# Adaptive layer norm network on eight cores: normalisation, window attention and routing joined in one stage

## The chip, the cores and the metric

The kernel runs on the 8 cores of one Trainium2 chip, in two groups of four (dies). Each core has its own engines: TensorE (PE in the rows; PEld is its weight load), VectorE (DVE), ScalarE (ACT), GpSimd (POOL) and SyncE (SP), which issues DMAs. The cores share nothing that this case touches; each works on its own rows of the batch. The metric is the device time of the slowest core, in microseconds (us).

## The reference, cut to what matters

Two layers are computed; the change lies in the first one's second half, a "light plus routed" block. With x of 1024 tokens by 256 features on a core:

```
h  = layernorm(x) * (1 + cb) + sb                 # normalisation
xn = h / norm(h) * 16 * gamma                     # rmsnorm
q, k, v = xn @ wq, xn @ wkv                       # 8 heads of 64, windows of 128 tokens
light = softmax(q k^T / 8) v @ wo                 # inside each window of 128
s = h @ routing_token                             # raw scores, two routers (256 and 512 tokens chosen)
50 x:  a = log k - logsumexp(s + b);  b = -relu(s + a)
scores = exp(s + a + b);  top_k(scores)           # threshold and places of the chosen tokens
x = x + gb * (light + heavy attention of the chosen tokens)
```

The 50 rounds on s are a chain: each needs the sum of the one before over all tokens.

## The kernel before

Activations lie with features on the 128 partitions and tokens along the free dimension, in float32. `build` calls stages one after another; each ends with a barrier, and in each the engines have a written-out order of instructions with semaphores between them. What concerns us runs in this order: `causal_stage`, `norm_stage` with `route=True` (tag n1), `route_and_light_stage` (tag li), `routed_stage`.

`norm_stage` treats the 1024 tokens as two halves of 512. TensorE multiplies by a matrix of ones to get mean and variance (L271, L276), VectorE centres and scales, TensorE forms the raw scores `p_rt` (L282) and the sum of squares `p_nn` (L286), ScalarE turns the latter into `r2`, 1/norm, by Ln and Exp (L308, L311), and VectorE writes `Y = h * r2` (L339). The raw scores go to DRAM.

`route_and_light_stage` reads the raw scores back as `S`, 16 values on each of 128 partitions (L932), and walks over 8 windows of 128 tokens. GpSimd multiplies a window of `Y` by gamma (`gx`, L949); TensorE projects it to q, k (L971, 128 columns at a time) and v (L990), forms scores (L1001), transposes the probabilities (L1010), multiplies by v (L1020) and by wo (L1031). ScalarE does the exponentials (L1117) and copies; VectorE does the maxima (L1237), the division (L1242, L1244), the copies of keys and transposed probabilities and the final addition to X (L1252). Projections of window i+1 stand between the parts of window i.

The routing chain is dealt out among this work as 62 steps, 9 places in a window: 49 of kind "descend" (VectorE `mn` with its sum, L1155; TensorE product with a block matrix to `p_r`, L959), of which every seventh moves a reference point (four small VectorE operations, two exponentials, L1185 to L1198); "level" (Ln, two small operations, Exp; L1099 to L1101); 8 of kind "digit", which search the threshold four bits at a time among the final scores (L1169 to L1176, TensorE L962); and 4 of kind "end" (places of the chosen tokens). The places go to DRAM and back and are transposed at the very end (L1082), and two copies (L1295, L1296) close the stage.

## Time and profile before

| | |
|---|---|
| median of 3 runs | 912.42 us (908.55 to 913.4) |
| the profiled execution's own time | 911.53 us |
| its span, first to last instruction, slowest core (core 2) | 909.6 us |
| spans of the other cores | 899.6 to 906.4 us |
| mean granted TensorE clock of core 2 | 0.878 |
| PE, DVE, ACT, POOL busy, share of the span | 80%, 51%, 39%, 11% |
| the two stages concerned | 273.0 to 442.8 us |

The granted clock is 1.0 at 2.4 GHz and 0.5 at 1.2 GHz; a value between is a mixture over the stretch. A busy share is a mean over stages with different limits, so the stage is read from its own stretch.

### The profile page before, as it was taken

The numbers are of one execution on the slowest core, as the hardware profiler recorded it, in microseconds if no ns is written. First come the engines' busy times: TensorE is split into PE (matmuls) and PEld (weight loads), VectorE is DVE, ScalarE is ACT, GpSimd is POOL, SyncE is SP. The second block draws the span as 40 slices with busy tenths as digits, with TensorE's granted clock in tenths as the row PEclk, the third lists the DMA queues.
The fourth block names the chain that finished last, engine by engine and source line by source line (L and its number), as shares of the span: only waits on it lengthen the run. The fifth ranks groups of instructions, "written<-read, shape, count | busy, mean of one in ns | idle before, by whom it ended". The sixth has DMA issues, their size and how long they took to land. (4 is left out here: it accounts for less than half of the span.)

```text
span 909.6 us, 11507 instructions; the slowest of 8 cores (899.6 to 909.6 us)
## 1 busy us (share of the span) xinstructions
PE 725.0 (80%) x3936; PEld 436.5 (48%) x3936; DVE 459.6 (51%) x1305; ACT 354.5 (39%) x805; POOL 95.8 (11%) x99
## 2 busy tenths in 40 slices
PE   4785679999887598987898782849798699889697
PEld 2353223343332477775554541323476475367374
DVE  0554958887324355566403736336685224677132
ACT  1330025556724333342113314234675332676241
POOL 0006000000000000000000000304331002432000
PEclk9885569999998799988599896969899699989799
DMA  8266990000004000000100004405000000000000
GB/s 206 85 201 111 160 212 2 2 2 2 2 0 139 1 1 1 1 1 3 47 1 0 1 1 119 142 3 194 1 1 2 0 1 1 1 1 2 1 0 30
DMA packets 29083, 38.23 MB, mean 42 GB/s; under 512 B 4648, under 2 KB 19368, under 8 KB 29024
## 3 DMA queue, kind: packets, MB, share of 16 engines
q1 hardware_dynamic: 28928, 37.38, 16.3%
q8 instruction: 32, 0.52, 0.3%
q14 instruction: 27, 0.22, 0.1%
q10 hardware_dynamic: 96, 0.10, 0.0%
HBM read 31.45 MB, written 5.92 MB: 41 GB/s over the span
## 5 line engine op out<-in xcount | busy, mean ns | idle before, releaser
L774 ACT ACTIVATE ca_pt<-ca_p_s 128x512 f32<-128x512 f32 (+3 forms) x192 | 79.3, 496 | 99.0 <-PE ca_p_s L678 82.0
L659 PE MATMUL ca_p<-ca_ks,ca_qs 96*128 96x512 bf16 (+3 forms) x152 | 52.8, 372 | 17.1 <-DVE ca_mp L791 6.2
L791 DVE CUSTOM_DVE_ANT_0 ca_p<-ca_p,g_band 128x256 f32<-128x256 f32 (+3 forms) x98 | 47.2, 511 | 13.8 <-PE ca_p L659 11.3
L675 PE MATMUL ca_p_s<-ca_qs,ca_ks 99*128 99x512 bf16 (+3 forms) x192 | 52.2, 342 | 2.4 <-DMA ca_qs<-ca_mt 2.2
L1589 ACT ACTIVATE g_Y<-g_X,lo_nm,lo_rn 128x256 f32<-128x256 f32 x80 | 46.9, 591 | 0.0
L659 PEld LDWEIGHTS ca_p<-ca_ks,ca_qs 96*128 96x128 bf16 x152 | 14.5, 101 | 60.4 <-DVE ca_mp L791 27.4
L687 PE MATMUL ca_p_o<-ca_pt,ca_vg 128*32 128x512 f32 (+3 forms) x384 | 42.4, 515 | 1.2 <-DVE ca_osb L817 0.6
L794 DVE TENSOR_REDUCE ca_mp<-ca_p 128x1 f32<-128x512 f32 x54 | 35.4, 682 | 11.1 <-PE ca_p L659 10.8
L2295 DVE SCALAR_TENSOR_TENSOR ml_hh<-ml_p_a,g_ml_vec,ml_ge 128x320 f32<-128x320 f32 x24 | 13.2, 551 | 51.5 <-ACT ml_ge L2261 51.5
L1477 PE MATMUL lo_p_s<-lo_kt,lo_qt 64*128 64x256 f32 x160 | 25.8, 447 | 13.1 <-DVE lo_nm L1718 8.7
L2261 ACT ACTIVATE ml_ge<-ml_p_g,g_ml_vec 128x320 f32<-128x320 f32 x24 | 12.7, 527 | 54.1 <-PE ml_p_g L2225 54.1
L2225 PE MATMUL ml_p_a<-ml_hn,g_ml_w 128*128 128x320 f32 x96 | 32.0, 458 | 0.0
L1709 DVE CUSTOM_DVE_ANT_0 g_X<-lo_p_s,g_mask 128x256 f32<-128x256 f32 x80 | 29.0, 418 | 5.7 <-PE lo_p_s L1477 5.7
L2225 PE MATMUL ml_p_g<-ml_hn,g_ml_w 128*128 128x320 f32 x96 | 31.4, 452 | 0.0
L1428 PE MATMUL lo_p_t<-g_lo_wk,g_YL 128*128 128x512 f32 x44 | 23.4, 663 | 9.2 <-PEq L96 9.2
L675 PEld LDWEIGHTS ca_p_s<-ca_qs,ca_ks 99*128 99x128 bf16 x192 | 19.3, 101 | 18.8 <-ACT ca_pt L774 7.4
L971 PE MATMUL li_p_q<-li_gx,g_li_wq 128*128 128x128 f32 x128 | 21.3, 321 | 8.1 <-POOL li_gx L949 8.1
L1445 PE MATMUL lo_p_t<-g_ident,g_Y 128*128 128x128 f32 x160 | 26.8, 296 | 1.1 <-POOL g_Y L1398 1.0
L1117 ACT ACTIVATE li_pr<-li_p_s,li_nm 128x128 f32<-128x128 f32 x64 | 22.4, 370 | 12.9 <-DVE li_nm L1237 12.8
L1398 POOL TENSOR_TENSOR g_Y<-g_Y,lo_sm 128x512 f32<-128x512 f32 x20 | 20.8, 1038 | 62.9 <-DVE lo_sm L1722 62.9
L678 PE MATMUL ca_p_s<-g_mkq,g_idb 128*128 128x128 bf16 x128 | 26.6, 230 | 0.0
L2233 PE MATMUL ml_p_w<-ml_hh,g_ml_w 128*128 128x320 f32 x96 | 26.5, 432 | 0.0
(347 smaller groups left out, 1575.0 us busy)
## 6 DMA issues: line engine op xcount, KB each, us to landing
part_dram<-sp_part SPq DMA_DIRECT2D x12, 256.0 KB, 2.7
g_ml_w<-in_mlp_w_dram SPq DMA_DIRECT2D x2, 1536.0 KB, 14.4
ca_qs<-part_dram SPq DMA_DIRECT2D x18, 128.0 KB, 11.5
ca_ks<-part_dram SPq DMA_DIRECT2D x18, 128.0 KB, 12.3
v_dram<-sp_v SPq DMA_DIRECT2D x2, 1024.0 KB, 5.0
g_wmod<-in_wmod_dram SPq DMA_DIRECT2D x1, 1536.0 KB, 14.7
ca_vg<-v_dram SPq DMA_DIRECT2D x3, 512.0 KB, 16.6
g_ml_w<-in_mlp_w_dram SPq DMA_DIRECT2D x2, 768.0 KB, 14.9
```

What stands on the lines that cost most here:

```text
L659: pe.matmul(bank[:, 0:c1 - c0], qs[r][0:R0, j, t * P:(t + 1) * P], ks[r][0:R0, j, c0:c1], start=True, stop=True).then_inc(s_s1, 1)
L675: ins = pe.matmul(p_s[j][:, c0:512], ks[u][0:R0 + 3, j, kt * P:(kt + 1) * P], qs[u][0:R0 + 3, j, n * 512 + c0:(n + 1) * 512], start=True, ...
L678: ins = pe.matmul(p_s[j][:, c0:c0 + P], idb[:, :], mkq[:, :], start=False, stop=True)
L687: pe.matmul(p_o[32 * j:32 * j + 32, c0:512], vg[u][:, kt, j, :], pt[:, st % 2, j, c0:512], start=(kt == 0), stop=(kt == 4 * n + 3), tile_p ...
L774: act.activation(pt[:, st % 2, j, c0:512], p_s[j][:, c0:512], ACT.Exp).then_inc(s_ex, 1)
L791: dve.tensor_tensor_reduce(bank[:, 0:c1 - c0], bank[:, 0:c1 - c0], band[:, 512 - (c1 - c0):512], 1.0, -3.0e38, ALU.add, ALU.max, mp[:, t, ...
L794: dve.tensor_reduce(mp[:, t, c, j:j + 1], bank[:, 0:c1 - c0], AX_X, ALU.max).then_inc(s_mx[n % 2], 1)
L1445: ins = pe.transpose(bank[:, m * P:(m + 1) * P], x[:, m * P:(m + 1) * P], g["ident"][:, :])
L1589: act.activation(pr[:, R % 2, e, mi, :], sc[:, R % 2, e, mi, :], ACT.Exp, bias=nm[:, R % 2, e, mi:mi + 1], scale=rn[:, at_q(a) + h:at_q(a) ...
L1709: dve.tensor_tensor_reduce(sc[:, R % 2, e, mi, :], p_s[e][:, mi * KW:(mi + 1) * KW], mk, 1.0, -3.0e38, ALU.add, ALU.max, mx[:, R % 2, e, m ...
L2225: ins = pe.matmul(pp[m % 2][:, :], w1[:, k, x, m * P:(m + 1) * P], hn[:, k, :], start=(k == 0), stop=(k == DK - 1))
L2233: ins = pe.matmul(p_w[n][:, :], w2[:, k, n * P:(n + 1) * P], hh[:, k, :], start=(k == 0), stop=(k == FM - 1))
```

## The change

The two stages become one, `light_stage`, with the same arithmetic of normalisation and attention in another order, and a different way to the threshold:

- The projections of all tokens come first: 24 groups of 512 columns (q, k, v of the first 512 tokens, then of the second). q and k are projected from `h`, before the division by the norm, and multiplied by `r2` as VectorE takes them out of PSUM. `Y = h * r2` moves from VectorE to GpSimd and serves v. The first two groups stand among the normalisation's own products.
- Gamma is multiplied into the weights (six GpSimd operations of 128x512 in `causal_stage`, between two of its copies `rqe`) instead of into each window.
- The 8 windows follow without projections. Two windows are in flight: scores of window i+2, exponentials of i+1, values of i-1; the product with wo takes two windows (256 columns) at once.
- The routing chain has 54 steps: the 8 digits are no longer steps of their own. They search among the raw scores (`Z`) in parts that hang on every fifth group of "descend" steps. 23 steps lie among groups 9 to 23, then 5 to a window.
- The reference point moves every 13 steps in place of 7, and starts 25 lower.
- The weights of the next stages are fetched after the raw scores came back, not at the start.

Core of the diff:

```diff
-PER_REF = 7
+PER_REF = 13
+REF_SHIFT = 25.0
...
                 for n in range(2 * NR):
+                    if n == 2 * NR - 3:
+                        fetched(pool, s_ahead, g["causal_ahead"])
+                        for w in (g["li_wq"], g["li_wk"], g["li_wv"]):
+                            for k in range(DK):
+                                pool.tensor_tensor(w[:, k, :], w[:, k, :], g["li_gam"][:, k:k + 1].to_broadcast([P, HID]), ALU.mult)\
...
+        NG, PER_BLOCK = 24, 12
+        BANKS = (6, 2, 3, 4, 0, 1, 6, 2, 3, 4, 0, 1) + (5, 6, 4) * 4
...
+        steps = [("descend", n) for n in range(N_DESC)] + [("level", 0)] + [("end", n) for n in range(4)]
+        places = [("group", x, y) for x in range(9, NG) for y in ((0, 1) if x % 2 else (1,))]
+        places += [("window", x, y) for x in range(NW) for y in range(5)]
...
+                    if kind == "q":
+                        dve.scalar_tensor_tensor(qt[:, n, tok[b]], bank[BANKS[x]][:, :], float(DH) ** -0.5, r2[b][:, :], ALU.mult, ALU.mult)\
...
                 for i in range(NW):
-                    n, more = i + 1, i + 1 < NW
-                    if more:
-                        project_q(n, (0, 1))
-                    route(at(i, 0))
...
                     transposes(i, 0)
+                    route(at("window", i, 0))
+                    if i + 2 < NW:
+                        scores(i + 2)
+                    route(at("window", i, 1))
                     transposes(i, 1)
+                    route(at("window", i, 2))
+                    if i:
+                        values(i - 1)
+                    route(at("window", i, 3))
+                    if i >= 3:
+                        output((i - 3) // 2, (i - 3) % 2)
+                    route(at("window", i, 4))
```

TensorE at the start of the stretch, before (`n_` is the normalisation, `li_` the window stage; the branch rows are the border of the two):

```order
L271 MATMUL n_p_mean<-g_X,g_ones 128x512 x4
L276 MATMUL n_p_var<-n_sq,g_ones 128x512 x4
L282 MATMUL n_p_rt<-n_h,g_rtok 2x512 x2
L286 MATMUL n_p_nn<-n_hs,g_ones 128x512 x2
L282 MATMUL n_p_rt<-n_h,g_rtok 2x512 x2
L286 MATMUL n_p_nn<-n_hs,g_ones 128x512 x2
L256 UNCONDITIONAL_BRANCH
L953 UNCONDITIONAL_BRANCH
L971 MATMUL li_p_q<-li_gx,g_li_wq 128x128 x8
```

The same place of TensorE after (`li_b` are the PSUM banks of the joined stage):

```order
L1049 MATMUL li_b<-g_X,g_ones 128x512 x4
L948 MATMUL li_b<-li_sq,g_ones 128x512 x4
L954 MATMUL li_b<-li_h,g_rtok 2x512 x2
L985 MATMUL li_b<-li_h,g_li_wq 128x512 x2
L961 MATMUL li_b<-li_hs,g_ones 128x512 x2
L954 MATMUL li_b<-li_h,g_rtok 2x512 x2
L985 MATMUL li_b<-li_h,g_li_wq 128x512 x2
L961 MATMUL li_b<-li_hs,g_ones 128x512 x2
L985 MATMUL li_b<-li_h,g_li_wq 128x512 x4
L985 MATMUL li_b<-li_h,g_li_wk 128x512 x6
```

Group products of 512 columns now stand between and directly behind the normalisation's, where there was a stage border.

TensorE in one early window, before:

```order
L971 MATMUL li_p_k<-li_gx,g_li_wk 128x128 x4
L959 MATMUL li_p_r<-li_tot,g_li_blkk 128x1
L1010 MATMUL li_p_t<-g_ident,li_pr 128x128 x4
L990 MATMUL li_p_v<-g_li_wv,li_gx 128x512
L959 MATMUL li_p_r<-li_tot,g_li_blkk 128x1
L990 MATMUL li_p_v<-g_li_wv,li_gx 128x512
L1020 MATMUL li_p_o<-li_pt,li_v 64x128 x8
L959 MATMUL li_p_r<-li_tot,g_li_blkk 128x1
L1001 MATMUL li_p_s<-li_kt,li_qt 128x128 x8
```

One window of TensorE after (window 1), whole:

```order
L1026 MATMUL li_b<-g_ident,li_pr 128x128 x4
L999 MATMUL li_p_r<-li_num,g_li_blkr 128x16
L1000 MATMUL li_p_r<-li_tot,g_li_blkk 128x1
L1017 MATMUL li_b<-li_kt,li_qt 128x128 x8
L1000 MATMUL li_p_r<-li_tot,g_li_blkk 128x1
L1026 MATMUL li_b<-g_ident,li_pr 128x128 x4
L1000 MATMUL li_p_r<-li_tot,g_li_blkk 128x1
L1035 MATMUL li_b<-li_pt,li_v 64x128 x8
L1000 MATMUL li_p_r<-li_tot,g_li_blkk 128x1 x2
```

The projections between the steps are gone; the last two steps follow each other with nothing between in windows 1 and 2, and with half an output product from window 3 on.

VectorE in a window before, from the addition of the window ahead to the copy of the keys (`mn` is the descend step):

```order
L1252 SCALAR_TENSOR_TENSOR g_X<-li_p_v,g_MOD,g_X 128x128 x2
L1242 RECIPROCAL li_sm<-li_sm 128x4
L1244 TENSOR_TENSOR li_pr<-li_pr,li_sm 128x512
L1155 TENSOR_SCALAR li_mn,li_tot<-li_E,li_p_r 128x16
L1242 RECIPROCAL li_sm<-li_sm 128x4
L1244 TENSOR_TENSOR li_pr<-li_pr,li_sm 128x512
L1155 TENSOR_SCALAR li_mn,li_tot<-li_E,li_p_r 128x16
L1281 COPY li_pt<-li_p_t 128x512
L1155 TENSOR_SCALAR li_mn,li_tot<-li_E,li_p_r 128x16
L1233 COPY li_kt<-li_p_k 128x512
```

VectorE in a window after (transposed probabilities copied, maxima of window i+2, division of window i+1; `hit`, `thr`, `C`, `cmp`, `num` are the search):

```order
L1376 COPY li_pt<-li_b 128x512
L1244 SCALAR_TENSOR_TENSOR li_hit<-li_p_r,li_tgt,li_C 128x16
L1262 TENSOR_SCALAR li_mn,li_tot<-li_E,li_p_r 128x16
L1246 TENSOR_REDUCE li_thr<-li_hit 128x1
L1342 TENSOR_REDUCE li_nm<-li_b 128x4
L1262 TENSOR_SCALAR li_mn,li_tot<-li_E,li_p_r 128x16
L1342 TENSOR_REDUCE li_nm<-li_b 128x4
L1347 RECIPROCAL li_sm<-li_sm 128x4
L1349 TENSOR_TENSOR li_pr<-li_pr,li_sm 128x512
L1262 TENSOR_SCALAR li_mn,li_tot<-li_E,li_p_r 128x16
L1237 TENSOR_TENSOR li_C<-li_thr,g_li_cand 128x16
L1238 TENSOR_TENSOR li_cmp<-li_Z,li_C 128x256
```

The parts of the search stand between the descend steps, and the key copy of before is gone from here to the groups.

## Rows read from the trace of the kernel before

**Rows 1.** The page: its span and the granted clock by slices.

```profile
span 909.6 us, 11507 instructions; the slowest of 8 cores (899.6 to 909.6 us)
...
PEclk9885569999998799988599896969899699989799
```

**Rows 2.** Stretches: length, busy us by engine (instructions), granted clock, DMA share, GB/s.

```profile
273.00:303.70 30.70, 17.55 (x32) 5.16 (x32) 12.49 (x20) 14.47 (x16) 0.00 (x0) 0.81 0.33 103
303.70:316.00 12.30, 10.70 (x64) 8.37 (x64) 3.06 (x10) 2.48 (x3) 1.67 (x6) 0.78 0.01 1
316.00:396.00 80.00, 71.03 (x596) 60.78 (x598) 42.79 (x187) 33.21 (x133) 3.76 (x10) 0.98 0.01 1
396.00:442.80 46.80, 35.14 (x218) 28.96 (x218) 23.71 (x78) 12.31 (x44) 0.75 (x2) 0.70 0.01 2
```

**Rows 3.** Timeline, normalisation and before it: start, length, engine, operation, [idle before].

```profile
260.20 10.46 PE L752 MATMUL ca_p_s<-g_OA,g_wo 128*128 128x512 f32 x24
...
286.48 3.57 PE L282 MATMUL n_p_rt<-n_h,g_rtok 128*2 128x512 f32 x4 [5.29 <-DVE n_h L327]
...
294.68 1.98 PE L286 MATMUL n_p_nn<-n_hs,g_ones 128*128 128x512 f32 x4
...
299.37 1.33 ACT L311 ACTIVATE n_r<-n_l,g_bias 128x512 f32<-128x512 f32 x2
```

**Rows 4.** Timeline, TensorE in windows 1 and 2 at full clock.

```profile
332.99 1.14 PE L971 MATMUL li_p_q<-li_gx,g_li_wq 128*128 128x128 f32 x8
...
333.96 0.28 PE L959 MATMUL li_p_r<-li_tot,g_li_blkk 128*128 128x1 f32 x2
...
334.10 1.14 PE L971 MATMUL li_p_q<-li_gx,g_li_wq 128*128 128x128 f32 x8
...
340.35 1.09 PE L1020 MATMUL li_p_o<-li_pt,li_v 128*64 128x128 f32 x16
...
343.21 1.16 PE L1001 MATMUL li_p_s<-li_kt,li_qt 64*128 64x128 f32 x16
```

**Rows 5.** Timeline, VectorE: the first reference point and its step; two steps in a row.

```profile
315.58 0.14 DVE L1185 TENSOR_SCALAR li_dl<-g_li_rc 128x1 f32<-128x1 f32 x1
...
317.07 0.23 DVE L1155 TENSOR_SCALAR_CACHE_REDUCE li_mn<-li_E,li_w 128x16 f32<-128x16 f32 x1
...
331.34 0.23 DVE L1155 TENSOR_SCALAR_CACHE_REDUCE li_mn<-li_E,li_w 128x16 f32<-128x16 f32 x1
...
332.09 0.23 DVE L1155 TENSOR_SCALAR_CACHE_REDUCE li_mn<-li_E,li_p_r 128x16 f32<-128x16 f32 x1
```

**Rows 6.** Timeline, exponentials of half a window and its division.

```profile
316.69 0.35 ACT L1117 ACTIVATE li_pr<-li_p_s,li_nm 128x128 f32<-128x128 f32 x1
...
318.20 0.18 DVE L1242 RECIPROCAL li_sm<-li_sm 128x4 f32<-128x4 f32 x1 [0.90 <-ACT li_pr L1117]
...
318.42 0.69 DVE L1244 TENSOR_TENSOR li_pr<-li_pr,li_sm 128x512 f32<-128x512 f32 x1
```

**Rows 7.** Timeline, the level step and the first two digits' starts.

```profile
394.90 1.28 ACT L1099 ACT_TABLE_LOAD   x1
...
397.68 0.22 ACT L1101 ACTIVATE li_sc<-li_t 128x16 f32<-128x16 f32 x1
...
398.00 0.18 DVE L1169 TENSOR_TENSOR li_C<-li_thr,g_li_cand 128x16 int32<-128x16 int32 x1 [1.12 <-ACT li_sc L1101]
...
400.12 0.17 DVE L1169 TENSOR_TENSOR li_C<-li_thr,g_li_cand 128x16 int32<-128x16 int32 x1
```

**Rows 8.** Timeline, the last window at the lower clock and the stage's last copy.

```profile
434.24 1.97 PE L1020 MATMUL li_p_o<-li_pt,li_v 128*64 128x128 f32 x16 [0.69 <-ACT li_pt L1135]
...
436.93 3.79 PE L1031 MATMUL li_p_v<-li_os,g_li_wo 128*128 128x128 f32 x16 [0.72 <-ACT li_os L1141]
...
442.64 0.17 DVE L1296 COPY g_FAC<-li_p_r 128x16 f32<-128x16 f32 x1
```

**Rows 9.** Two stretches of six us in the digits, columns as in rows 2.

```profile
412.00:418.00 6.00, 3.15 (x24) 2.77 (x24) 4.54 (x16) 0.40 (x1) 0.00 (x0) 1.00 0.00 0
419.00:425.00 6.00, 6.00 (x22) 3.46 (x24) 1.89 (x8) 1.19 (x2) 0.00 (x0) 0.50 0.00 0
```

**Rows 10.** Timeline: GpSimd in the causal stage, and VectorE beside GpSimd in a later stage.

```profile
235.46 0.64 POOL L643 COPY ca_rqe<-ca_rq 128x512 f32<-128x512 f32 x1 [20.20 <-DVE ca_rq L821]
...
807.01 1.04 POOL L1398 TENSOR_TENSOR g_Y<-g_Y,lo_sm 128x512 f32<-128x512 f32 x1 [1.43 <-DVE lo_sm L1722]
807.02 1.57 DVE L1727 TENSOR_TENSOR g_Y<-g_Y,lo_sm 128x512 f32<-128x512 f32 x1
```

More of the change, by code:

```diff
@@ L931, in _ @@
             def _(sp):
-                sp.dma_start(S[:, :], g["s_dram"].rearrange("r (a c) -> (r a) c", c=CH)).then_inc(s_rload, 16)
+                for i in two:
+                    sp.wait_ge(s_sst, i + 1)
+                    sp.dma_start(g["s_dram"][:, tok[i]], srow[i][:, :]).then_inc(s_sout, 16)
+                sp.wait_ge(s_sout, 32)
+                sp.dma_start(S[:, 0:CH], g["s_dram"].rearrange("r (a c) -> (r a) c", c=CH)).then_inc(s_rload, 16)
+                fetch(sp, s_ahead, ahead)
                 sp.wait_ge(s_fin, 1)
@@ L1018, in values @@
                         for e in range(2):
[L1019 to L1029 removed]
+                            x = 2 * m + e
@@ new lines, in output @@
+                    ins.then_inc(s_wo, 1)
+                for i in two:
+                    for k in range(DK):
+                        ins = pe.matmul(p_mean[i][:, :], g["ones"][:, :], X[:, k, tok[i]], start=(k == 0), stop=(k == DK - 1))
+                    ins.then_inc(s_mean, 1)
+                for i in two:
+                    variance(i)
+                raw_scores(0)
+                for x in range(NG):
+                    group(x)
+                    if x < 2:
+                        squares(x)
+                    if x == 0:
+                        raw_scores(1)
+                    if x == 6:
+                        pe.wait_ge(s_start, 1)
+                        pe.matmul(p_r[0:1, 0:P], mx[:, :], g["ident"][:, :], start=True, stop=True).then_inc(s_startp, 1)
+                    if x == 7:
+                        pe.wait_ge(s_start, 3)
+                        pe.wait_ge(s_ini, 2)
+                        pe.matmul(p_r[:, 0:1], rowr[:, :], one[0:1, 0:1], start=True, stop=True).then_inc(s_startp, 1)
+                    route(at("group", x, 1))
+                    if x in (13, 15):
+                        scores(x // 2 - 6)
@@ L1078, in _ @@
+                values(NW - 1)
+                output(2, 1)
+                for n in range(2):
+                    output(3, n)
                 pe.wait_ge(s_ld, 32)
-                pe.wait_ge(s_fin, 1)
                 for n, src in enumerate((slots, fs)):
@@ L1293, in _ @@
-                add(NW - 1)
+                for x in range(NG):
+                    if x in (6, 7, 8):
+                        start(x - 6)
+                    route(at("group", x, 0))
+                    if x:
+                        evacuate(x - 1)
+                    route(at("group", x, 1))
+                    if x in (15, 17):
+                        for e in two:
+                            maxima(x // 2 - 7, e)
+                    if x in (21, 23):
+                        normalise(0, x // 2 - 10)
@@ L1294, in _ @@
+                for j in (2, 3):
+                    add(j)
                 dve.wait_ge(s_turned, 1)
```

563 lines of the change are left out of this document (295 added, 268 removed).

## The prediction

> **What bounds the kernel now.** I read the page first, for the span and the clock row [rows 1]: the change touches slices 12 to 19 of 40, and the clock row dips to 5 and 6 in several of them. Then the stretches [rows 2], where the reader is to see four different limits. The normalisation (273.0 to 303.7, 30.7 us) has TensorE busy for 17.5 us only: it is a chain over engines. The start of the window stage (12.3 us) runs at a mean clock of 0.78, because TensorE stood idle before it. In the 80 us from 316 to 396 TensorE is busy for 71.0 at a clock of 0.98: TensorE is the bound there, with projections filling its gaps. From 396 to 442.8 (46.8 us; level, digits, last windows) the clock is 0.70 and TensorE is busy 35.1 us, much of it slow. The digits are a chain: one costs 2.12 us from its first operation to the next one's [rows 7], and six us of them keep TensorE busy for 3.15 at full clock, after which the clock falls and the same engine is busy for 6 of 6 us at 0.50 [rows 9]. So what can be won is the 43 us outside of the 80, and what can be lost is the filling of the gaps within it.
>
> **Prices.** At 2.4 GHz: a float32 product of 512 columns is two instructions, 24 instructions took 10.46 us, 0.436 each [rows 3], so a group (2 k x 2) is 1.74. Eight instructions of 128 columns and one step start 1.11 us apart [rows 4], so 0.111 an instruction: the 16 of a window's q cost 1.78, four windows' 7.1 against 4 x 1.74 = 7.0. The wide form saves next to nothing. A step's product costs 0.22 by the same rows. Values 1.09, scores 1.16 [rows 4]. At 1.2 GHz values cost 1.97 and 16 instructions of the output product 3.79 [rows 8], so nearly twice. From one descend operation to the next is 0.75 at least [rows 5]; the first reference point takes 317.07 - 315.58 = 1.5 us to its descend operation [rows 5]. Four exponentials take from 316.69 to 318.20, 1.5 us, and a division 0.9 from the reciprocal to its end at 319.11 [rows 6].
>
> **Normalisation and groups.** Up to 286.5 nothing changes: the clock is low there and one raw-score pair takes 3.57 [rows 3]. Two groups (about 2.9 while the clock rises, then 1.74) go between the products, which end at 299.7 in place of 294.68 + 1.98 = 296.7 [rows 3], so r2 comes 3.1 us later, at 303.8. In exchange TensorE never stops: 22 more groups from 299.7 are 38.3 us. On top come 23 steps and 5 search sums (28 x 0.22 = 6.2), two score sets (2.3) and the two start products (0.5): 347.0. Waits: in odd groups VectorE has only one 512-column product (0.87 us) between two steps, but must take a bank out of PSUM (0.7) and do a search part (0.3 to 0.7) in between; I count about 0.3 us in three such places, 0.9. The reference point at step 0 waits 0.5; that at step 13 has one product as its cover and waits 1.7. Sum 3.1, first window at 350.1, with all projections and 23 of the 54 steps done.
>
> **Five windows with steps.** One window after, at full clock, counted from the transposes: VectorE copies them (0.7), step; scores end at 2.2; maxima; step 2 at 3.2; values at 3.4 to 4.5; ScalarE then copies the sums (0.6) and only behind this does the second four exponentials (5.2 to 6.7), VectorE divides (to 7.6) and does the last step, whose product is out at 8.15. Behind that in-order wait stand the last step and the next window's transposes: this chain is the period, not TensorE's work, which is 4.4 us (6.1 with output from window 3 on). Window 0 has no values but a reference point (9.2), 1 and 2 take 8.15, 3 has the other reference point (10.2), 4 an addition (8.7): 44.4. With the array at 1.2 GHz the same count gives 10.5, 11.2, 11.2, 11.8 and 12.4: 57.1. Which clock holds? TensorE busy 3.3 of 9.2 us and 4.4 of 8.15 is like the first line of rows 9, which was followed by the lower clock; at the lower clock the first 7.6 of 11.2 us are unbroken work, like its second line, behind which the clock was back. I take an alternation: 9.2, 9.5, 9.5, 10.4, 8.9 = 47.5.
>
> **Rest.** The window with the level step: the level takes from 394.90 to 398.0, 3.1 us [rows 7], and stands alone in VectorE's and ScalarE's order: 11.2 high, 14 low, I take 12. The last two windows and the tail (values, three output pairs behind additions, 2 us of slot transposes, which TensorE does at the very end as before): 21.2 high, 31 low; dense from its ninth us on, so 26. Stage end: 350.1 + 47.5 + 12 + 26 = 435.6, against 442.8 [rows 8]: 7.2 us less.
>
> **Small terms.** The six gamma products of 128x512 are 1.04 us each by a like operation [rows 10], 6.2 us behind the fifth `rqe` copy; GpSimd waits 20.2 us before the sixth [rows 10], so its own delay is hidden. But a VectorE operation with two SBUF inputs, 0.69 us alone [rows 6], took 1.57 when it started 0.01 us after a GpSimd operation [rows 10]. The causal stage has three small ones of this kind near that place: 0 to 3 us, I take 0.5. The later fetch of weights costs nothing: they are needed after 435. The digits no longer run alone: this is inside the counts.
> The Trainium skill (SBUF — State Buffer, section "SBUF: two separate sides") says that GpSimd and such a VectorE operation take a shared port pair in turns, whole instructions at a time. By that rule the moved `Y` products (1.04 each, four) would not hold up the evacuations beside them, which have one input in PSUM, and the sum stays; a reading of the row as general slowing would add up to 3 us there.
>
> Against the profiled execution's own 911.53: 911.5 - 7.2 + 0.5 = 904.8. The median is 0.9 above that execution, so I say 905.
>
> **Rivals.**
> (a) The clock stays high through the windows: 350.1 + 44.4 + 11.2 + 21.2 = 426.9, 15.9 us less, 896. For it: one window at 0.98 mean clock has gaps of 1.5 us. Against: rows 9.
> (b) The clock stays low: 350.1 + 57.1 + 14 + 31 = 452.2, 9.4 us more, 921, slower than before. The place is windows 0 to 6, where projections no longer fill TensorE's gaps. It decides once the mean clock there is under about 0.67 (between 426.9 and 452.2, the break-even 442.8 lies six tenths of the way to the low count). For it: the stretch 396 to 442.8 had 0.70 with a like share of work [rows 2]. Against: the unbroken 7.6 us.
> The Trainium skill (TensorE: Matmul & The Clock Gate, section "HAM oscillation — how this bites in real kernels") speaks for it: bursts of matmuls with idle time between them each begin at half rate. As a mechanism of this kernel that is the low count above, 921; how often it strikes is what rows 9 leave open.
> (c) VectorE's order is the bound: it has 7.4 us of work per window with the search in it (copy 0.7, two maxima 1.4, two divisions 1.8, five steps 1.6, search 1.6, reference 0.3) and waits for products in between. One more us in each of the first seven windows eats the gain: 442.6, 912. For it: five short waits in a row, each of 0.75. Against: the wait for the exponentials (1.9 us) takes up the largest parts.
> (d) The change does not take the start away, since evacuations wait for r2 (303.8) and seven banks are all that TensorE can fill ahead: six groups are then done and the seventh is free at 304.6, while TensorE comes at 306.6. I give that little.
>
> **Chances.** Forecast (902 to 909): 0.45. (a) 0.17. (c), and others that leave the time within 0.5%: 0.22. (b) 0.14. Rest 0.02. A measurement of this kernel can tell about 0.5%, 4.6 us. Faster by more: 0.17 + 0.43 of the forecast's 0.45 = 0.60; same 0.25; slower 0.15. Range: from (a), 896, to where (b) has begun, 917.
>
> **What would show it.** TensorE without a gap over 1 us from 286 to 349 except at one reference point, first transposes near 350; clock 0.95 or more there. Window periods between 8 and 11.5 with the clock going up and down; the second four exponentials behind the sums' copy, VectorE's reciprocal waiting for them. No time of its own for digits. Stage end near 436. Wrong if the first transposes come after 356 (groups held by VectorE), or if windows take over 11 at a clock near 0.5, or under 8.5 at 1.0. The rest of the program should be unchanged within 1 us, but for the clock at which the next stage starts.

## The result and the profile after

The changed kernel takes **897.8 us** (median of 4 runs, three of them 896.66 to 898.15; the kernel before, beside it, 912.3, median of 4). The ratio is **0.984**, 95% interval 0.982 to 0.987: 14.4 us faster, where 7.4 were forecast. The profiled execution took 896.66. In some executions of any kernel several cores show a lower granted clock and take longer (one of the changed kernel's four took 985.06 and counts in no ratio); in the first and third of the three later sets of runs nearly all did, those of the kernel before too (926 to 1003 and 935 to 948), so these sets are read by the stage, on cores whose attention tail takes its usual 14.4 to 15.3 us.

Page of the changed kernel, span and granted clock by slices, as [rows 1]:

```profile
span 894.9 us, 10969 instructions; the slowest of 8 cores (889.4 to 894.9 us)
...
PEclk9895579999998999579899896969899699989799
```

Slices counted from 0, of 22.4 us. Slice 13 (normalisation and the start) reads 9 where it read 7; slices 17 to 19, which read 8 8 5, now read 7 9 8; and slice 16 is new as a low one, 5 where it was 9. The page is of core 7, where windows 0 to 4 lie in slices 15 to 17. All following rows are of core 2, where this stage starts at the same time in both kernels (the last operation that reads `rqe` ends at 260.1 before, 260.2 after). Five stretches that answer to [rows 2]: normalisation, start of the groups, groups with steps, windows 0 to 4, level to end.

```profile
273.00:299.70 26.70, 20.21 (x38) 6.52 (x39) 9.29 (x15) 11.12 (x12) 0.15 (x2) 0.87 0.00 1
299.70:314.80 15.10, 15.10 (x38) 6.25 (x36) 7.61 (x20) 3.85 (x7) 4.97 (x4) 1.00 0.66 209
314.80:350.80 36.00, 33.96 (x145) 18.97 (x144) 20.54 (x93) 7.76 (x29) 0.00 (x0) 1.00 0.00 1
350.80:400.60 49.80, 38.10 (x260) 33.56 (x261) 29.64 (x117) 21.03 (x100) 0.00 (x0) 0.69 0.00 1
400.60:430.80 30.20, 22.55 (x178) 17.80 (x177) 12.58 (x40) 11.28 (x36) 0.00 (x0) 1.00 0.01 2
```

157.8 us in place of 169.8. TensorE's busy time fell by 4.5 only (134.4 to 129.9, at other clocks than before); the rest of the 12 us is idle time that went. From 299.7 to 350.8 TensorE is busy for 49.1 of 51.1 us at clock 1.0, which [rows 2] had only for 316 to 396. The whole loss against that sits in the fourth row: windows 0 to 4 at a mean clock of 0.69.

Averages over the eight cores, from the end of the last operation that reads `rqe` (the causal stage's attention ends there) to the first transposes of the attention weights and on to the `SLOT` copy: before 59.8 + 123.5 = 183.3 us, after 90.8 + 80.5 = 171.3. The mean span of the eight cores fell by 12.3 us (904.6 to 892.3): 12.0 in this stage, 1.2 in the next (from the `SLOT` copy to the last product of the routed stage 95.6 to 94.4), and 0.9 given back elsewhere. The slowest core's time fell by 14.9 in these two executions; the 2.6 between lie in the spread of the cores, not in the change. The prediction named a cause for the next stage's share, its clock at the start. The first 12 us of the routed stage on core 2, before and after, columns as above:

```profile
442.80:454.80 12.00, 10.34 (x27) 5.93 (x28) 8.62 (x24) 2.39 (x4) 0.00 (x0) 0.60 0.32 88
```

```profile
430.90:442.90 12.00, 10.23 (x32) 6.03 (x33) 8.64 (x24) 2.36 (x4) 0.00 (x0) 0.86 0.27 87
```

The same work at clock 0.86 instead of 0.60, behind a tail at full clock instead of one at 0.54. That link is not shown for all cores: the tail is at 1.00 on seven of eight now, but the first 12 us behind it stand at 0.72 on five of the eight, and cores 5 and 7 gained nothing there (95.7).

**Normalisation and groups.** Timeline of core 2 after (start, length, engine, operation), against [rows 3] and [rows 5]:

```profile
288.72 3.32 PE L954 MATMUL li_b<-li_h,g_rtok 128*2 128x512 f32 x4 [5.29 <-DVE li_h L1195]
291.97 1.98 PE L985 MATMUL li_b<-li_h,g_li_wq 128*128 128x512 f32 x4
...
299.23 1.88 PE L961 MATMUL li_b<-li_hs,g_ones 128*128 128x512 f32 x4
...
303.82 1.34 ACT L1119 ACTIVATE li_r<-li_l,g_bias 128x512 f32<-128x512 f32 x2
...
314.80 0.23 DVE L1262 TENSOR_SCALAR_CACHE_REDUCE li_mn<-li_E,li_w 128x16 f32<-128x16 f32 x1
...
336.81 0.40 PE L999 MATMUL li_p_r<-li_num,g_li_blkr 128*128 128x16 f32 x2 [1.15 <-DVE li_mn L1262]
...
350.83 0.63 PE L1026 MATMUL li_b<-g_ident,li_pr 128*128 128x128 f32 x4 [0.83 <-DVE li_pr L1349]
```

The squares end at 301.1 (forecast 299.7), the exponentials that give r2 end at 305.2 (forecast 303.8); step 0 is at 314.80, 2.3 us sooner than before although r2 is 4.5 us later; the only hole of over 1 us in TensorE's work up to the windows is the reference point at step 13 (1.15 us here). First transposes at 350.83; the forecast was 350.1.

**Windows.** Stretches from one window's first transposes to the next one's, windows 0 to 4, core 2:

```profile
350.80:359.50 8.70, 4.31 (x37) 3.80 (x37) 6.36 (x25) 4.82 (x26) 0.00 (x0) 0.83 0.00 1
359.50:370.50 11.00, 8.06 (x54) 7.39 (x55) 5.68 (x22) 3.99 (x18) 0.00 (x0) 0.66 0.01 1
370.50:381.50 11.00, 8.26 (x54) 7.59 (x54) 5.68 (x22) 3.99 (x18) 0.00 (x0) 0.50 0.00 0
381.50:392.60 11.10, 10.61 (x62) 9.27 (x62) 6.66 (x27) 4.30 (x20) 0.00 (x0) 0.59 0.01 2
392.60:400.65 8.05, 6.91 (x62) 5.56 (x62) 5.30 (x22) 3.98 (x18) 0.00 (x0) 1.00 0.00 0
```

Windows 1 and 2 hold the same work (54 and 54 matmuls). The reader is to see that window 2 at clock 0.50 takes 11.0 and window 4, with 8 products more, 8.05 at 1.00: the clock is worth 3 us a window. At 0.50, TensorE worked without a break from 370.07 to 378.3 in window 2, and the clock did not rise; it rose between 389 and 391, within window 3. The chain inside a window, of window 1 at the lower clock:

```profile
364.84 1.97 PE L1035 MATMUL li_b<-li_pt,li_v 128*64 128x128 f32 x16
...
366.86 0.60 ACT L1151 ACTIVATE li_os<-li_b 128x512 f32<-128x512 f32 x1 [1.53 <-PE li_b L1035]
367.35 0.36 ACT L1144 ACTIVATE li_pr<-li_b,li_nm 128x128 f32<-128x128 f32 x1
...
368.96 0.18 DVE L1347 RECIPROCAL li_sm<-li_sm 128x4 f32<-128x4 f32 x1 [2.69 <-ACT li_pr L1144]
...
369.78 0.23 DVE L1262 TENSOR_SCALAR_CACHE_REDUCE li_mn<-li_E,li_p_r 128x16 f32<-128x16 f32 x1
...
370.07 0.53 PE L1000 MATMUL li_p_r<-li_tot,g_li_blkk 128*128 128x1 f32 x2 [2.94 <-DVE li_mn L1262]
```

These are the values, the sums copy (L1151), the second four exponentials (L1144), the reciprocal, the division and the last step, and TensorE stands for 2.94 us: the chain of the prediction, link by link, each begun as the one ahead of it ends. ScalarE had been idle for 1.53 us ahead of the sums copy, with the scores of the exponentials long there. Last, the level step and the end:

```profile
400.68 1.28 ACT L1130 ACT_TABLE_LOAD   x1
...
403.45 0.22 ACT L1132 ACTIVATE li_sc<-li_t 128x17 f32<-128x17 f32 x1
...
411.40 0.34 SPq L917 DMA_DIRECT2D slot_dram<-li_cs  x1
...
425.86 3.69 PE L1043 MATMUL li_b<-li_os,g_li_wo 128*128 128x256 f32 x16 [1.06 <-DVE g_X L1357]
...
430.76 0.16 DVE L1395 COPY g_FAC<-li_p_r 128x16 f32<-128x16 f32 x1
```

The routing result is on its way to memory at 411.4, 19 us ahead of the stage's end; before, its last operation was at 428.4. The end is now set by attention alone. The last window of the kernel before, 56 matmuls, on core 2 and on core 7 of one execution:

```profile
430.86:442.70 11.84, 9.30 (x56) 7.98 (x56) 2.18 (x7) 1.19 (x2) 0.00 (x0) 0.54 0.01 3
```

```profile
428.44:436.50 8.06, 5.50 (x56) 4.61 (x56) 2.19 (x7) 1.19 (x2) 0.00 (x0) 1.00 0.01 4
```

With all eight digits ahead of it, this window took 11.9 us at a clock of 0.54 on seven cores and 8.1 at 1.00 on core 7. In the changed kernel, the output product of two windows, 16 instructions of 256 columns, takes 3.69 at full clock.

**Small term.** GpSimd's gamma products, and the VectorE operation beside one of them, after; then the same operation before:

```profile
219.39 2.04 POOL L599 TENSOR_TENSOR g_li_wv<-g_li_wv,g_li_gam 128x512 f32<-128x512 f32 x2
220.45 1.02 DVE L763 TENSOR_TENSOR ca_nm<-ca_mp 128x32 f32<-128x32 f32 x1
```

```profile
220.36 0.19 DVE L801 TENSOR_TENSOR ca_nm<-ca_mp 128x32 f32<-128x32 f32 x1
```

One small operation took 1.02 us instead of 0.19 and ended with the GpSimd product. This is as the Trainium skill has it (SBUF — State Buffer, section "SBUF: two separate sides"). The causal stage takes no longer for it (260.1 before, 260.2 after): the 0.8 us are hidden, so the term was 0, not 0.5. The general slowing that the prediction weighed against this did not come: four evacuations of a bank to `qt` beside GpSimd's `Y` products took 2.48 us together, and one without them 0.69.

### The profile page after: what moved, and what is told of

It is laid out like the page before. It is cut to its first block and busy times, and to the rows that moved or that the text cites. A ratio compares the mean times of both kernels' runs of the same rounds, so it can differ in the third digit from the quotient of the medians.

```text
span 894.9 us, 10969 instructions; the slowest of 8 cores (889.4 to 894.9 us)
## 1 busy us (share of the span) xinstructions
PE 718.1 (80%) x3682; PEld 417.3 (47%) x3682; DVE 458.2 (51%) x1294; ACT 346.8 (39%) x790; POOL 100.8 (11%) x93
## 5 line engine op out<-in xcount | busy, mean ns | idle before, releaser
L2394 DVE SCALAR_TENSOR_TENSOR ml_hh<-ml_p_a,g_ml_vec,ml_ge 128x320 f32<-128x320 f32 x24 | 13.2, 551 | 50.2 <-ACT ml_ge L2360 50.2
L2360 ACT ACTIVATE ml_ge<-ml_p_g,g_ml_vec 128x320 f32<-128x320 f32 x24 | 12.7, 527 | 52.4 <-PE ml_p_g L2324 52.4
L1000 PEld LDWEIGHTS li_p_r<-li_tot,g_li_blkk 128*128 128x128 f32 x98 | 19.8, 235 | 24.8 <-DVE li_mn L1262 18.8
L1000 PE MATMUL li_p_r<-li_tot,g_li_blkk 128*128 128x1 f32 x98 | 19.6, 269 | 11.3 <-DVE li_mn L1262 11.1
L396 PE MATMUL sp_p_x<-sp_hn,g_wqk 128*128 128x512 f32 x32 | 17.9, 717 | 12.0 <-issue 7.2
## 6 DMA issues: line engine op xcount, KB each, us to landing
ca_ks<-part_dram SPq DMA_DIRECT2D x18, 128.0 KB, 10.7
```

Source lines behind the costliest of these rows:

```text
L1000: pe.matmul(p_r[:, 0:1], blk_k[:, :], tot[:, :], start=True, stop=True).then_inc(s_w, 1)
```

## The experiments

Theory: (1) the start of the attention, filled with groups, and the digits, moved under other work, bring the gain; (2) what a window takes is the in-order chain through ScalarE; (3) windows 1 to 3 take 11 us in place of 8 because of the clock, which falls for TensorE's gaps. Rivals: the period of a window is VectorE's own work with the search in it; the start would be late anyway; the search costs the same wherever it stands. No run takes by itself the new order of the windows (two in flight, the product with wo over two windows), the wide groups, gamma in the weights, or the start 25 lower. "Stage" is the time from the last use of `rqe` to the `SLOT` copy (the expectations say: from the last `rqe` copy), mean of eight cores, where no cores are named: before 183.3, after 171.3. "Windows" are periods in us of windows 0, 1, 2, 3, 4.

### Exponentials ahead of the sums copy (the changed kernel)

```diff
+                    if i + 1 < NW:
+                        exps(i + 1, 1)
                     if i:
                         sums_copy(i - 1)
                     route(at("window", i, 3))
-                    if i + 1 < NW:
-                        exps(i + 1, 1)
```

> The changed kernel, with the second four exponentials of a window put ahead of the copy of the attention sums in ScalarE's order. Theory (the period of a window is the in-order chain values, sums copy, second exponentials, division, last step): the copy (0.62 us at the high clock, and with it the wait for the values, which end at 4.5 us of a window) leaves the chain, a window at clock 1.0 takes 6.8 to 7.3 instead of 8.1, one at 0.5 takes 9.2 to 10 instead of 11.0; in all 5 to 8 us less than the changed kernel, ratio to the kernel before 0.976 to 0.980. Rival (VectorE's own work and the waits of five steps are the period): no change, 0.984. Second rival (shorter windows only leave TensorE less to do per window at the lower clock): gain in some windows, none in the stage.

Stage 160.8, **10.5 us less** than the changed kernel. Windows on cores 2, 3, 6 and 7: 8.2, 8.7, 6.7, 8.1, 7.0, then 8.6, 5.3 and 14.2; on the other four 8.3, 8.9, 8.9, 11.1 to 11.7, 7.0. Window 4 at clock 1.0 went from 8.1 to 7.0. A window of core 6 in this kernel, at clock 1.0:

```profile
366.56 1.09 PE L1035 MATMUL li_b<-li_pt,li_v 128*64 128x128 f32 x16
366.60 0.36 ACT L1144 ACTIVATE li_pr<-li_b,li_nm 128x128 f32<-128x128 f32 x1
...
367.97 0.62 ACT L1151 ACTIVATE li_os<-li_b 128x512 f32<-128x512 f32 x1
...
368.34 0.18 DVE L1347 RECIPROCAL li_sm<-li_sm 128x4 f32<-128x4 f32 x1
...
369.45 0.38 PE L1000 MATMUL li_p_r<-li_tot,g_li_blkk 128*128 128x1 f32 x2 [1.25 <-DVE li_mn L1262]
```

The exponentials now run beside the values, and TensorE waits 1.25. The chain is shown to be the period: VectorE has the same work in both kernels. The gain was above the 5 to 8 us that I expected because windows 2 and 3 kept the full clock on half of the cores. The kernel's own time has no ratio in this set (its runs 899 to 931, those of the kernel before 926 to 1003).

Run again with the third set:

> The kernel with the second four exponentials ahead of the sums copy once more, on another chip, for a ratio (the first chip's times spread over 30 us outside of this stage). By the stage alone it was 160.8 us from the last rqe copy to the SLOT copy, the changed kernel 171.3: theory 10 us less than the changed kernel, ratio to before 0.972 to 0.977. Rival (what the stage gives is lost at the clock of a later stage): 0.980 or more.

Stage 164.7 to 166.7 on cores 2 to 7, windows 8.3, 8.9, 8.9, 11.8, 7.0: the pattern of cores 0 and 1 of the first run, on all six. So the edit is worth 5 to 8 us of the stage on the cores where windows 2 and 3 are slow, and 14 where the clock holds (157.4 on four cores of the first run). Its effect on the kernel's time stays inconclusive (934 against 945 as medians, runs spread over 27 us).

### Filler in windows 0 to 2 (the changed kernel)

```diff
+                def filler(n):
+                    for _ in range(n):
+                        pe.matmul(p_w[:, 0:2 * WIN], wq[:, 0, 0:P], h[0][:, 0, 0:2 * WIN], start=True, stop=True)
...
                     if i:
                         values(i - 1)
+                    else:
+                        filler(4)
                     route(at("window", i, 3))
                     if i >= 3:
                         output((i - 3) // 2, (i - 3) % 2)
+                    else:
+                        filler(4)
```

> The changed kernel with filler on TensorE: in windows 0, 1 and 2, four products of 256 columns (0.22 us per instruction pair half, 0.44 each at the high clock by the 512-column rows, so 1.75 us) between step 3 and step 4, where TensorE waits for the division, and in window 0 four more in the place of the missing values. The results are not used. Theory (windows 1 to 3 take 11 instead of 8.1 because TensorE's gaps bring the lower clock): clock 1.0 in windows 0 to 4, windows 1 to 3 at 8.1 to 8.7 us, 6 to 9 us less than the changed kernel, ratio to before 0.975 to 0.978. Rival (the lower clock is not brought by these gaps, or the filler at 1.2 GHz lies on the chain): windows unchanged or up to 1.5 us longer each, 0.984 to 0.990.

Stage 165.0, 6.3 less, on every core windows 8.4 to 8.5, 8.1, 8.1 to 8.2, 9.2 to 9.8, 8.1. Windows 0 to 3 of core 6 (clock is the third number from the end):

```profile
352.90:361.30 8.40, 7.26 (x52) 6.01 (x53) 6.25 (x25) 4.80 (x26) 0.00 (x0) 1.00 0.00 1
361.30:369.40 8.10, 6.89 (x62) 5.54 (x62) 5.59 (x23) 3.94 (x19) 0.00 (x0) 1.00 0.01 2
369.40:377.60 8.20, 6.99 (x62) 5.64 (x63) 5.69 (x23) 4.04 (x19) 0.00 (x0) 1.00 0.01 2
377.60:386.80 9.20, 6.95 (x61) 5.53 (x62) 6.56 (x28) 4.23 (x21) 0.00 (x0) 1.00 0.00 1
```

More work and less time: with TensorE busy for 7.26 of 8.4 us in window 0, in place of 4.31 of 8.7, the clock stays at 2.4 GHz in windows 1 and 2 and each takes 8.1 instead of 11.0. In window 3 it holds on seven cores (9.3 instead of 11.1 to 11.8) and falls for a part on core 5 (9.8, clock 0.83). Part (3) of the theory is shown for windows 1 to 3 of this kernel. The stage gained less than the windows did, since on four cores windows 5 and 6 now ran at 0.78 and 0.60. The Trainium skill (TensorE: Matmul & The Clock Gate, section "HAM oscillation — how this bites in real kernels") tells of a kernel whose bursts of matmuls, each cut off from the next by a wait for a DMA, start at the lower clock every time. The fall is the same here, behind gaps of 1 to 3 us that VectorE's steps leave and no DMA.

### Both edits together, and filler in window 3 too

> Both edits together: exponentials ahead of the sums copy, and the filler in windows 0 to 2. Theory: windows at clock 1.0 and 6.8 to 7.5 us each, 9 to 13 us less than the changed kernel, ratio to before 0.970 to 0.975. Rival (filler of 1.75 us and the shorter chain do not fit in one window): no better than the better of the two alone.

Stage 159.0, 12.3 less; windows 8.4, 7.0, 7.0, 9.1 to 11.0, 7.0. The two add up for windows 1 and 2 (7.0, neither alone reached it in both), but not for the stage, where they gave 10.5 and 6.3 alone: in window 3 the clock fell all the same.

```diff
                     if i >= 3:
                         output((i - 3) // 2, (i - 3) % 2)
+                        if i == 3:
+                            filler(3, 2 * WIN)
```

> Exponentials first and filler in windows 0 to 2 (159.0 us from the last rqe copy to the SLOT copy), with three more filler products in window 3, where the clock still fell in that kernel (9.1 to 10.9 us at 0.5 in its middle; without the fall 8.1). Theory: window 3 at 8.1 to 8.8 at clock 1.0, no window lower, stage 157 to 158 us, ratio to before 0.968 to 0.973. Rival (filler in front of the last step delays it more than the clock gives): 159 to 161.

Stage 158.4 to 160.2 on cores 0, 1 and 4 to 7, no better than without the edit: the rival. Windows 2 and 3 of core 6:

```profile
374.70:381.70 7.00, 6.66 (x64) 5.66 (x62) 5.64 (x22) 3.87 (x18) 0.00 (x0) 1.00 0.01 2
381.70:392.50 10.80, 9.58 (x69) 8.00 (x68) 6.62 (x27) 4.28 (x20) 0.00 (x0) 0.84 0.00 1
```

The fall in window 3 comes behind windows in which TensorE was busy for 6.66 of 7.0 us, and was not stopped by more work in window 3. A reference point stands there, whose chain TensorE waits for before the filler is reached; whether that gap brings the fall was not tried.

### The start undone (the changed kernel)

```diff
-                raw_scores(0)
+                for i in two:
+                    raw_scores(i)
+                for i in two:
+                    squares(i)
+                pe.wait_ge(s_r3, 2)
                 for x in range(NG):
                     group(x)
-                    if x < 2:
-                        squares(x)
-                    if x == 0:
-                        raw_scores(1)
```

> The changed kernel with the filling of the start undone: TensorE does the raw scores and squares of both token blocks first and waits for both r2 before the first projection group; everything behind it is as in the changed kernel. Theory (the start is where most is won: groups fill the time in which the normalisation chain leaves TensorE idle): first transposes 6 to 10 us later than in the changed kernel (two groups no longer interleaved, 3.5 us, and five groups no longer done during the chain), then the same 80 us of windows; ratio to before 0.991 to 0.996. Rival (evacuations would be late anyway, and TensorE only stands at a later place): not over 3 us later, 0.985 to 0.988.

904.3 us, ratio 0.9915 (0.989 to 0.994): 6.5 us of the 14.4 given back. Stage 177.0, first transposes 5.7 later (96.5 in place of 90.8), windows 8.6, 11.0, 10.8, 11.0, 8.1: as in the changed kernel. TensorE on core 2:

```profile
289.13 3.70 PE L961 MATMUL li_b<-li_hs,g_ones 128*128 128x512 f32 x8
296.92 8.83 PE L985 MATMUL li_b<-li_h,g_li_wq 128*128 128x512 f32 x16 [4.09 <-ACT li_r L1119]
```

TensorE stands for 4.1 us until r2 is there, with no group done yet. The start is shown: its filling is worth 6 us, a little under the 6 to 10 that I expected, and rival (d) of the prediction fell.

### Digits: six of eight left out, in either kernel

```diff
-                        if n % 5 == 3 and j <= N_DIG:
+                        if n % 5 == 3 and j <= DIGS:
```

(the same at the other places of the search, with `DIGS = 2`), and in the kernel before

```diff
-        steps += [("digit", n) for n in range(N_DIG)] + [("end", n) for n in range(4)]
+        steps += [("digit", n) for n in range(2)] + [("end", n) for n in range(4)]
```

> The changed kernel with six of the eight digits of the threshold search left out (so the selection is by a coarser threshold). Theory (the search among raw scores lies under other work): 0 to 2 us less between the last rqe copy and the SLOT copy. Rival (VectorE's order and the search products are part of the period of groups and windows 0 to 2): 4 us less or more, as six digits are 7 us of VectorE work and 12 instructions on TensorE.

> The kernel before with six of its eight digits left out (coarser threshold). A digit takes 2.12 us from its first operation to the next one's. Theory (they stand alone at the end of the routing chain, and only partly beside attention work, and they bring the lower clock): 8 to 17 us less from the last rqe copy to the SLOT copy. Rival (the end of the stage is held by TensorE's attention work at its clock, not by the digits): 0 to 4 us less, which would mean that the gain of the change is in the order of windows and groups and not in moving the search.

In the changed kernel: 896.4 us, ratio 0.983 (0.980 to 0.986), not to be told from the 0.984 of the whole search; stage 169.7, 1.6 less, windows 8.3, 10.5, 10.5, 10.7, 7.7. In the kernel before, whose result is then not the same, as it chooses by the coarser threshold: 896.5 us, **ratio 0.983 (0.980 to 0.985)**; stage 171.4, 11.9 less. Six digits thus cost 2.0 us each where they stood in a chain, and 0.27 each spread under groups and windows. The difference, 10.3 us, is most of the 12.0 that the stage gained. The digits' own length is enough for that: six of 2.12 us [rows 7] are 12.7. Of the low clock behind them they explain a part only. The same last window as above, with six digits gone, core 2:

```profile
415.60:426.40 10.80, 7.97 (x56) 6.92 (x56) 2.27 (x7) 1.33 (x4) 0.00 (x0) 0.68 0.01 2
```

It is still at 0.66 to 0.68 on all eight cores, in place of 0.54 on seven, and about 1 us shorter. VectorE's order (rival (c)) has a part in the period, but only 0.3 to 0.5 us a window.

### A reference point every 7 steps (the changed kernel)

```diff
-PER_REF = 13
+PER_REF = 7
```

> The changed kernel with a reference point every 7 steps, as the kernel before had it, instead of every 13: three more points. Theory (a point is 1.5 us of a chain behind which the last step of a window or a group's product waits): 1 to 4 us more, ratio to before 0.986 to 0.989. Rival (points lie under the wait for the exponentials): within 1 us of the changed kernel, 0.984.

Stage 179.2 to 179.6 on cores 0, 1, 4 and 5, 176.0 to 182.3 over all eight with the same mean: **8 us more**, above the 1 to 4 that I had expected. On those four, first transposes 94.7 (+3.9); windows 6.5 to 6.7, 12.4, 12.5, 12.4, 9.8 to 10.0. Windows 0 to 2 of core 4:

```profile
348.90:355.40 6.50, 3.88 (x37) 3.34 (x38) 5.39 (x20) 3.02 (x15) 0.00 (x0) 1.00 0.00 1
355.40:367.80 12.40, 8.19 (x54) 7.28 (x53) 6.62 (x27) 5.68 (x28) 0.00 (x0) 0.55 0.01 1
367.80:380.30 12.50, 8.68 (x54) 7.61 (x55) 6.67 (x27) 4.18 (x20) 0.00 (x0) 0.50 0.00 1
```

Window 0, without a point now, takes 6.5 instead of 8.65; windows 1 and 2, with one each, 12.4 instead of 11.0. A point costs 1.4 to 2.1 us in a window, and two more in the groups 3.9 together. Not all of the 8 us are the points' own: windows 4 and 6, which have none in either kernel, take 9.8 at a clock of 0.65 and 6.9 at 0.75 on core 4, where core 2 of the changed kernel has 8.1 and 5.3 at 1.00. By this run the small number in the change, 13 for 7, is no smaller a part of it than the start.

The three parts (digits 10.3, points 8, start 5.7) are each measured against another rest and sum to 24, twice the 12.0 of the stage; the points were not tried in the kernel before. On the other side stands what the change gave up: no projections between the windows' own products, and so windows 1 to 3 at the lower clock, 3 us each.

### Value groups as the filler (two versions, and more steps in groups)

Four projection groups that only later windows need (values of windows 4 to 7) are moved from ahead of the windows into windows 0, 0, 1 and 2, with the exponentials first:

```diff
+        EARLY_G = 20
+        LATE_G = {(0, 2): 20, (0, 3): 21, (1, 3): 22, (2, 3): 23}
...
-                for x in range(NG):
+                for x in range(EARLY_G):
...
+                    if i == 0:
+                        group(20)
                     if i:
                         values(i - 1)
                     route(at("window", i, 3))
+                    if i < 3:
+                        group(21 + i)
```

> The changed kernel with useful work as filler: the last four projection groups (values of windows 4 to 7, 1.74 us each at 2.4 GHz) are not done ahead of the windows but within them, two in window 0 (in the place of the missing values, and behind step 3), one each in windows 1 and 2 behind step 3; each has one step of the search inside, so the level step comes in window 5 as before. The second four exponentials also stand ahead of the sums copy. Theory (gap filling holds the clock, the chain has room): first transposes 8 us earlier, windows 0 to 2 not over 9 us each at clock 0.9 or more, 10 to 15 us less than the changed kernel, ratio to before 0.968 to 0.973. Rival (the windows' period is VectorE's steps, of which windows 0 to 2 now have one or two more, 0.75 us each): 4 to 6 us of it given back, 0.974 to 0.979. Second rival (the clock falls anyway, and each group then costs 3.5 us in the window): no gain over the kernel with the exponentials first.

Stage 163.7 to 173.1 on cores 2, 3, 6 and 7, mean 168.4: 3 us less than the changed kernel, where 10 to 15 were expected and the exponentials first alone had given 10.5. The first transposes came 7 to 8 us earlier on these cores, but windows 0 and 1 took 10.3 and 12.1 on two of them, at clocks of 1.00 and 0.77, and 14.8 and 13.2 on the two others, at 0.54 and 0.63. In window 0 ScalarE's in-order queue held the second four exponentials behind the evacuation of group 20. The mended order:

```diff
-        BANKS = (...) + (5, 6, 4, 5, 6, 4, 5, 6) + (6,) * 4
+        BANKS = (...) + (5, 6, 4, 5, 6, 4, 5, 6) + (5, 6, 6, 6)
...
                         exps(i + 1, 0)
+                    if i in (1, 2, 3):
+                        value_copy(20 + i)
...
                         exps(i + 1, 1)
+                    if i == 0:
+                        value_copy(20)
```

> As the kernel with four value groups moved into windows 0 to 2, but mended by what its trace shows: in window 0 ScalarE did the evacuation of group 20 ahead of the second four exponentials, and group 21 waited for group 20's bank. Now group 20 goes to the bank of the attention sums (free in window 0), and ScalarE evacuates groups 21, 22 and 23 one window later, behind the first four exponentials, where it stands idle. The second four exponentials stand ahead of the sums copy. Theory: first transposes 8 us earlier than in the changed kernel, windows 0 to 2 of 9, 7.5 and 7.5 us at clock 1.0 without filler, from the last rqe copy to the SLOT copy 152 to 155 us (changed kernel 171), ratio to before 0.965 to 0.970. Rival (VectorE's steps are the period when each of these windows has one or two more of them): 8.5 to 9 us each, 155 to 160.

**891.4 us, ratio 0.9775 (0.975 to 0.980)**: faster than both kernels, as the interval of the changed one begins at 0.982. Stage 161.5: first transposes 83.1 (7.7 sooner), then 78.5. Windows on six cores 9.0, 9.6, 7.7, 9.5 to 9.8, 7.4 to 7.7; on two, where the clock fell as window 0 began, 12.7 to 12.8, 12.1. Windows 0 and 1 of core 3:

```profile
341.90:350.90 9.00, 8.23 (x51) 5.21 (x51) 7.00 (x28) 4.24 (x19) 0.00 (x0) 1.00 0.00 0
350.90:360.50 9.60, 6.98 (x61) 5.15 (x61) 7.26 (x31) 4.54 (x21) 0.00 (x0) 1.00 0.01 3
```

Useful work holds the clock in windows 0 and 1 as the filler did, on six cores. But what the late groups add is not shown: this kernel also has the exponentials first, and these alone had a stage of 160.8 in one run (157.4 on its four best cores, against 159.5 on the best six here) and 164.7 to 166.7 in the other. The stage is above what I expected (152 to 155), and one reason shows in its periods: the level and the end steps come later, in windows 5 and 6 (10.4 and 8.3 to 8.6, the latter at a clock of 0.6, against 8.6 to 10.3 and 5.3 with the exponentials first alone). Two steps in every group should have moved them forward:

> As the kernel with late value groups, reordered (161.5 us from the last rqe copy to the SLOT copy), with two steps in every group from the tenth on, not only in the odd ones: five steps more before the windows, so that the level step comes in window 4 and the end steps in windows 4 and 5, no longer in 5 and 6. Theory (level and end steps are chains on VectorE that add 3 to 4 us to a window each, and cost less where TensorE's output and additions are not yet due): first transposes 1 to 2 us later, windows 5 and 6 of 8 and 5.3 in place of 10.4 and 8.5, stage 156 to 158 us, ratio to before 0.970 to 0.974. Rival (the same chain costs the same anywhere): window 4 takes what 5 and 6 give, stage 160 to 163.

Stage 167.2 on cores 6 and 7, worse; windows 5 and 6 did get shorter (9.5 and 4.9), but window 0 took 15.3, at a clock of 0.55. A reference point now fell into it, and ScalarE's part of the point stood behind the evacuation of a value group:

```profile
366.08 0.23 DVE L1309 TENSOR_SCALAR li_t<-li_S,li_ref 128x16 f32<-128x16 f32 x1
...
367.30 0.60 ACT L1153 ACTIVATE li_v<-li_b 128x512 f32<-128x512 f32 x1 [2.29 <-PE li_b L988]
367.79 0.19 ACT L1141 ACTIVATE li_fac<-li_nd 128x1 f32<-128x1 f32 x1
...
368.19 0.16 DVE L1314 TENSOR_TENSOR li_w<-li_p_r,li_fac 128x1 f32<-128x1 f32 x1 [1.88 <-ACT li_E L1142]
```

It is the same fault as in the first version, at another place; how much of the 15.3 us is the queue and how much the clock these rows do not tell. The ratio of 0.985 (0.972 to 0.998) is too wide to rank it.

## Why the prediction was right, and where it was off

The direction was right, and so was the mechanism of the start and of a window; the size was half of what was measured (-6.7 on the execution's own time against -14.9), and the place where most of it came from was misjudged. By its own steps, on core 2:

| step | forecast | measured |
|---|---|---|
| squares end, r2 | 299.7, 303.8 | 301.1, 305.2 (end of the exponential) |
| first transposes | 350.1 | 350.8 |
| windows 0 to 4 | 9.2, 9.5, 9.5, 10.4, 8.9 = 47.5 | 8.65, 11.0, 11.0, 11.1, 8.1 = 49.8 |
| level window | 12 | 9.6 |
| last two windows and tail | 26 | 20.6 |
| stage end | 435.6 | 430.8 |
| held-up VectorE operations | +0.5 | 0 |
| next stage | unchanged but for its clock | -1.9 here, -1.2 mean |

- **Normalisation and groups** held within 0.7 us, by two errors that cancel. Two groups among the products were priced at 2.9 and 1.74, together 4.6, but only 3.0 were added; they cost 4.4. The 1.4 us came back in the groups: TensorE had no wait at step 0 (15.10 of 15.10 us busy), where 0.5 was put down, and 1.15 at step 13 in place of 1.7. That the start is a real term is its experiment: 6 us.
- **Windows: mechanism right, clock mis-sized.** I counted each window at both clocks and took a mixture for each. The two counts of windows 1 and 2 fit: 8.15 against the filler run's 8.14, and 11.2 against 11.0; those of the windows with a reference point or an addition were 0.6 to 0.9 too high (window 3 at full clock 9.3 in the filler run, not 10.2; window 4 8.1, not 8.7). The mixture was wrong in kind. Windows 1 to 3 took the low count's time (mean clocks 0.66, 0.50 and 0.59 on core 2) and window 4 the high one's; +2.3 us. The alternation rested on unbroken work bringing the clock back within a window, and in window 2 some 8.2 us of it did not. The prediction's own sign of being wrong, over 11 us at a clock near 0.5, was met on its border by window 2 and passed by window 3 of three cores (11.8 at 0.50).
- **Level window, last windows and tail: the mis-sized terms, -2.4 and -5.4 us.** This is the step that failed. I took values between the high count (11.2 and 21.2) and the low one (14 and 31); the stretch ran at 1.00 in these rows. That is 5.6 us; the other 2.2 are the high counts themselves, as even at full clock the level window took 9.6 and the rest 20.6. Why the clock is high there now stays open. The digits, whose chain left TensorE idle for 3 of 6 us [rows 9], are gone from it, but they are no sufficient cause: the kernel before without six of them kept 0.66 to 0.68 in its last window, and with all of them had 1.00 on core 7.
- **The digits** were the largest single part: six of the eight cost 11.9 us of the stage, 2.0 each, so nearly all of their length [rows 7] lay on the path. The prediction never gave that number, and where it says what can be won it names "the 43 us outside of the 80": these are the normalisation and the start (30.7 + 12.3) and leave out the 46.8 us from 396 to 442.8, where the digits stood.
- **Reference points** every 13 steps were in my window counts, but their absence was not valued: 8 us by the experiment.
- **Rivals.** (a), all high, 896: the total came out near it by another way, as the windows 1 to 3 were low and the rest high. (b) was right for three windows and for nothing else; its break-even, a mean clock of 0.67 in windows 0 to 6, was not reached, as windows 0 to 4 had 0.69 and the rest 1.00. (c) has 0.3 to 0.5 us a window. (d) fell.

Open: why the clock falls in window 3 even behind windows in which TensorE was busy for 6.66 of 7 us, why the same last window has 0.54 on seven cores and 1.00 on the eighth, and why the same kernel keeps it on four cores and not on four others (exponentials first, windows 2 and 3).

## What to carry to other kernels

Where an in-order engine serves two streams, put ahead the one that somebody waits for: two operations of ScalarE in the other order gave 5 to 14 us of this stage, as mean of eight cores 10.5, where the whole restructuring gave 12.0. Price a serial chain at the end of a stage by its own length: six digits of 2 us cost 11.9 us there, and the same digits under other work 1.6. Where a stretch can run at either clock, count it at both and do not carry the old stretch's clock over: one and the same window took 11.9 and 8.1 us on two cores of one execution. And if work has to be laid somewhere, lay what is needed late into the gaps, and check each in-order queue that its evacuation joins.

## What the runs showed of the hardware

- Products whose results nobody reads made the stage 6.3 us shorter, by holding 2.4 GHz in windows 1 and 2 (8.1 us a window in place of 11.0) on all eight cores.
- TensorE's work of window 2 takes 5.1 us at full clock (exponentials first, core 6; the prediction counted 4.4), and still the window takes 11.0 in place of 8.1 us at the lower clock. An estimate from the rows: TensorE's own links in it (two sets of transposes 1.09 for 0.63, scores 2.08 for 1.16, values 1.97 for 1.09) make up 2.7 of the 2.9 us.
- At 0.50, 8.2 us of TensorE's work without a break (370.07 to 378.3, core 2 after) passed with no rise of the clock.
- One last window of the kernel before, 56 matmuls, ran at 0.54 on seven cores and at 1.00 on the eighth, with the same instructions ahead of it: 11.9 and 8.1 us.
- A VectorE operation of 128x32 with two SBUF inputs took 1.02 us beside a GpSimd product, 0.19 without.
